# Query norms by one GpSimd power, two PSUM copies on VectorE, first scores ahead of the transposes

## The chip, the cores and the metric

The kernel runs on one core of a Trainium2 chip. Its engines work side by side, each through its own list of instructions in order, and wait for each other with semaphores: TensorE (PE in the rows; PEld is its loading of weights), VectorE (DVE), ScalarE (ACT), GpSimd (POOL) and SyncE (SP, which starts transfers). The metric is the time of one execution on the device in microseconds (us), less is better. The kernel before took 439.07 us as the median of three runs (434.05, 439.07 and 440.31).

## The reference, cut to what matters

16 batch entries of 128 rows by 128 columns go through an attention layer and then a mixture of experts; both are in float32.

```
xn = ln(x, g_norm)
q = (xn @ Wq)                       # 16 heads of 64
k, v = split(xn @ Wkv)              # one head, shared by the 16; a null key and value in front
q = l2norm(q) * q_scale ; k = l2norm(k) * k_scale
sim = q @ k^T * 8 + attn_bias       # 128 x 129 for each head, causal
out = softmax(sim) @ v
y = ln(out @ Wout, g_out)
x + shared_expert(y) + sum over the 2 best of 7 experts of weight * expert(y)
```

`l2norm` divides each query of 64 numbers by its length, so a batch entry needs 16 reciprocal roots for each of its 128 rows.

## The kernel before, in words

The program has three stretches. Up to about 46 us it loads, normalises the rows, makes the keys and values and turns the first expert weights. From 46 to 276 us the attention runs. From there on, the experts run over tiles of 128 rows: 16 tiles of the shared expert, then 38 of the routed ones, whose rows are sorted by transfers that GpSimd issues.

The attention is a pipeline over batch entries, written by hand: every engine runs `step(t)` for t = 0 to 18, and at step t different parts of it belong to the entries t, t-1, t-2 and t-3. No planner sets the order. It is the order of the calls at the end of each engine's `step`, and `on(k)` drops a call where entry t-k does not exist. An entry has 16 heads in four chunks of four, and its 1024 query columns are two halves. At step t:

- TensorE projects both halves of the queries of entry t (`queries`, L1310), multiplies queries by keys for entry t-1 (`scores` 0 to 3, L1293), transposes the softmax weights of entry t-2 (`turn_p`, L1330) and multiplies them by the values (`mix`, L1346; chunk 3 of entry t-3 comes in step t), and projects entry t-3 (`project`, L1358). It also sums the squares of entry t's queries (`sum_squares`) and transposes the sums (`turn_sums`). All its products are recorded on L1181 and all its transposes on L1178, since two helpers issue them.
- ScalarE copies both halves of the queries out of PSUM (`keep_q`, L657), squares them (L666), takes the exponentials of entry t-1 (L675), copies the transposed weights (`keep_pT`, L690) and both halves of the mixed heads (`keep_oT`, L702).
- VectorE adds bias and mask to the scores, scales them by the reciprocal norms `rn` (L1007) and takes the maxima (L1011); that is one `scores` call for each chunk. It inverts the softmax sums (`invert`, L1019), copies the projected rows (L1024), and at the end of its step makes the reciprocal roots of entry t (`norms`, L1029: one guard on L1041, then 11 small dependent instructions on L805 to L811). In steps 0 and 1 it also splits the weights of four late experts (`low_expert`, L911), each after ScalarE has copied them; TensorE turns an expert's third matrix only after that. In step 14 it makes the roots of 12 entries' layer norm (`root_y`), in steps 15 and 16 it applies them (`scale_y`).
- GpSimd adds the mask to the bias (`add_mask`, L485) and scales the softmax weights (`norm_p`, L494). Its step t serves entries t-2 and t-3, so it runs about one step behind.

The reading of `rn` is guarded once for each entry:

```
                        if c == 0:
                            dve.wait_ge(rnorm_made, t)
```

and `project` waits for both copied halves of the mixed heads, one on either side of the order that this document follows:

```
                        pe.wait_ge(oT_kept, 2 * (t - 2))
```

Of the kernel before, what the change touches and what calls it, by code (L numbers as in the profile page):

```python
# [26 lines left out]
def adaln_ffn_kernel(nc: bass.Bass, x, cond, mask, g_norm, wq, wkv, q_scale, k_scale, null_bias, w0, b0, g0,  # L27
# [22 lines left out]
    CHAIN = 11  # L50
    CONSTS = 23
# [23 lines left out]
    with ctx:  # L75
# [3 lines left out]
        def sem(name):  # L79
            return ctx.enter_context(nc.semaphore(name))  # L80
# [64 lines left out]
        norm_in = sb("norm_in", [P, 2, 32])  # L145
# [7 lines left out]
        ints = sb("ints", [P, 2, H], I32)  # L153
        pT = sb("pT", [P, 2, HC * P])
# [12 lines left out]
        def rows_in_tile(tile, n):  # L167
# [74 lines left out]
        q_made, q_kept, q_squared, sumsq_made, rnorm_step, rnorm_made = (sem(n) for n in (  # L242
            "q_made", "q_kept", "q_squared", "sumsq_made", "rnorm_step", "rnorm_made"))
        biasm_made, scored, biased, maxed, exped, inv_made, p_normed = (sem(n) for n in (
            "biasm_made", "scored", "biased", "maxed", "exped", "inv_made", "p_normed"))
        p_turned, p_kept, pn_turned, pn_kept, mixed, oT_kept, y_made, y_kept = (sem(n) for n in (
            "p_turned", "p_kept", "pn_turned", "pn_kept", "mixed", "oT_kept", "y_made", "y_kept"))
# [159 lines left out]
        def _(pool):  # L407
# [38 lines left out]
            nc.gpsimd.memset(warm[:, :], 0.0).then_inc(const_made, 1)  # L446
            nc.gpsimd.memset(dest_ring[:, :], 0).then_inc(const_made, 1)
# [30 lines left out]
            def step(t, p, on):  # L478
# [16 lines left out]

                norm_p(2, 3)
# [78 lines left out]
        def _(act):  # L575
# [73 lines left out]
            def step(t, p, on):  # L649
                q = 1 - p  # L650

                def keep_q(c):
                    if on(0):
                        half = slice(c * HALF * P, (c + 1) * HALF * P)
                        act.wait_ge(q_made, 2 * t + c + 1)
                        need(act, scored, NCH * (t - 2) + 2 * c + 2)
                        nc.scalar.activation(qT[:, p, half].rearrange("p (k s) -> p k s", k=HALF),  # L657
                                             bank[4][:, :].rearrange("p (k s) -> p k s", k=HALF)[:, :, ::-1], ACT.Copy).then_inc(q_kept, 1)
# [38 lines left out]
                def keep_oT(g, back):  # L697
                    if on(back):
                        b = t - back
                        act.wait_ge(mixed, NCH * b + 2 * (g + 1))  # L700
                        need(act, y_made, b - 1)
                        nc.scalar.activation(oT[:, b % 2, g * HALF * P:(g + 1) * HALF * P].rearrange("p (k s) -> p k s", k=HALF),  # L702
                                             bank[6][:, :].rearrange("p (k s) -> p k s", k=HALF)[:, :, ::-1], ACT.Copy).then_inc(oT_kept, 1)
# [12 lines left out]
                keep_q(1)  # L716
# [14 lines left out]
                keep_oT(0, 2)  # L731
# [60 lines left out]
        def _(dve):  # L792
# [194 lines left out]
            def step(t, p, on):  # L987
                q = 1 - p

                def scores(c):  # L990
                    if on(1):
# [17 lines left out]
                        last.then_inc(biased, 1)  # L1009
                        dve.wait_ge(biased, n + 1)  # L1010
# [18 lines left out]
                def norms():  # L1029
                    if on(0):  # L1030
                        links = 0

                        def link(ins):
                            nonlocal links
                            links += 1
                            ins.then_inc(rnorm_step, 1)
                            dve.wait_ge(rnorm_step, CHAIN * t + links)
# [3 lines left out]
                        link(nc.vector.tensor_scalar(norm_in[:, 0, 0:H].rearrange("p (i j r) -> p i j r", j=GROUPS, r=2),  # L1041
                                                     sums.rearrange("p j (i r) -> p i j r", r=2), NORM_GUARD_SQ, None, ALU.max))
# [11 lines left out]
                if t == NB + 2:  # L1054
                    choose(0)
# [460 lines left out]
```

## Time and profile before

| | |
|---|---|
| runs shown | 434.05, 439.07, 440.31 us; median 439.07 |
| the profiled execution | 439.24 us, of which its span is 437.5 us |
| PE busy in the span | 358.7 us (82%), 2921 instructions |
| DVE, ACT, POOL busy | 291.3 (67%), 280.4 (64%), 228.6 us (52%) |
| mean granted TensorE clock | 0.921 of full speed |

### The profile page before, as it was taken

The page shows a single profiled execution, that of the slowest core. Times are in us where ns is not written, and L with a number is a line of the kernel's source. Part 1 is how long each engine was busy: PE and PEld are TensorE (multiplying, and loading weights), DVE is VectorE, ACT ScalarE, POOL GpSimd, SP SyncE. Part 2 cuts the span into 40 slices and gives each one's busy share as a digit, 9 for nine tenths or more (in the row PEclk, how much of TensorE's full clock was granted, in tenths as well). Part 3 has the DMA queues.
Part 4 walks back from the last instruction along what each step waited for, and adds up shares of the span by engine and source line. Part 5 has one row for each costly group of instructions (what it writes and reads, how often), then busy time and mean ns, then how long its engine had stood idle before and what let it go on. Part 6 is the DMA issues. An engine that isn't in the chain of part 4 may idle for free. (4 is left out here: it accounts for less than half of the span.)

```text
span 437.5 us, 10182 instructions
## 1 busy us (share of the span) xinstructions
PE 358.7 (82%) x2921; PEld 296.7 (68%) x2922; DVE 291.3 (67%) x1144; ACT 280.4 (64%) x935; POOL 228.6 (52%) x253
## 2 busy tenths in 40 slices
PE   0286776999999999999997979497939999989930
PEld 0285655677777777777775646397939999989930
DVE  2839385888888888888889873657514555555614
ACT  1384694999999999999996592364514444444510
POOL 5024843677777666676673360276740344444430
PEclk9996995999999999999998786769978999999985
DMA  7717299990000000000000000011121212122118
GB/s 209 220 33 198 69 208 199 187 161 1 1 1 1 3 1 1 3 1 2 2 1 2 2 0 1 6 56 51 49 58 31 62 49 60 49 60 58 32 25 269
DMA packets 39478, 26.54 MB, mean 61 GB/s; under 512 B 4464, under 2 KB 37130, under 8 KB 39438
## 3 DMA queue, kind: packets, MB, share of 16 engines
q1 hardware_dynamic: 33680, 19.55, 21.0%
q0 software_dynamic: 2240, 4.23, 2.8%
q10 hardware_dynamic: 3518, 2.26, 1.8%
q8 instruction: 20, 0.33, 0.3%
q14 instruction: 20, 0.16, 0.1%
HBM read 12.89 MB, written 13.54 MB: 60 GB/s over the span
## 5 line engine op out<-in xcount | busy, mean ns | idle before, releaser
L675 ACT ACTIVATE p_space<-p_space,low 128x129 f32<-128x129 f32 x256 | 99.0, 392 | 6.4 <-DVE low L1011 6.4
L494 POOL TENSOR_TENSOR p_space<-p_space,inv 128x516 f32<-128x516 f32 x64 | 66.9, 1047 | 66.2 <-DVE inv L1019 66.2
L1007 DVE SCALAR_TENSOR_TENSOR p_space<-bank,rn,biasm_space 128x129 f32<-128x129 f32 x256 | 72.0, 344 | 22.3 <-PE bank L1181 22.0
L485 POOL TENSOR_TENSOR biasm_space<-bias,madd 128x516 f32<-128x516 f32 x64 | 75.5, 1190 | 7.2 <-DVE p_space L1007 7.1
L536 POOL DMA_INDIRECT result_rows<-oT_space,dest_ring x38 | 37.3, 983 | 62.8 <-DVE dest_ring L1147 62.8
L760 ACT ACTIVATE biasm_space<-bank 128x384 f32<-128x384 f32 x54 | 26.5, 491 | 53.7 <-PE bank L1178 53.7
L1178 PE MATMUL bank<-ident,p_space 128*128 128x128 f32 (+1 forms) x272 | 48.4, 297 | 2.4 <-POOL p_space L494 2.1
L675 ACT ACTIVATION_READ_ACCUMULATOR p_space<-p_space,low 128x1 f32 x256 | 48.6, 190 | 0.0
L1181 PE MATMUL bank<-DT,biasm_space 128*128 (+1 forms) x324 | 46.3, 280 | 1.3 <-ACT biasm_space L760 1.3
L1181 PE MATMUL bank<-GH,yh 128*128 (+1 forms) x108 | 41.2, 382 | 6.7 <-DVE yl L1118 6.7
L690 ACT ACTIVATE pT<-bank 128x512 f32<-128x512 f32 x64 | 37.3, 582 | 14.0 <-PE bank L1181 12.9
L1011 DVE TENSOR_REDUCE low<-p_space 128x4 f32<-128x516 f32 x64 | 44.2, 691 | 2.2
L1181 PEld LDWEIGHTS bank<-DT,biasm_space 128*128 128x128 f32 x324 | 44.1, 196 | 1.9 <-issue 1.8
L1181 PE MATMUL bank<-pT,V 128*64 128x256 f32 x256 | 44.3, 430 | 0.1
L1181 PEld LDWEIGHTS bank<-KB,q_space 64*128 64x128 f32 x512 | 33.4, 192 | 15.7 <-issue 10.1
L1181 PE MATMUL bank<-KB,q_space 64*128 64x129 f32 x512 | 42.7, 297 | 1.1 <-DVE p_space L1007 1.1
L1178 PEld LDWEIGHTS bank<-ident,p_space 128*128 128x128 f32 (+1 forms) x272 | 31.2, 146 | 12.7 <-issue 4.9
L1181 PE MATMUL bank<-xnT,wq_sb 128*128 128x128 f32 x256 | 36.3, 286 | 1.5 <-ACT sq L666 1.5
L1181 PEld LDWEIGHTS bank<-xnT,wq_sb 128*128 128x128 f32 x256 | 31.9, 196 | 7.2 <-issue 5.2
L1181 PE MATMUL bank<-GH,yl 128*128 (+1 forms) x108 | 36.2, 335 | 0.0
L1181 PE MATMUL bank<-GL,yh 128*128 (+1 forms) x108 | 36.1, 334 | 0.0
L1118 DVE TENSOR_TENSOR yl<-bank,yh 128x128 fp32r<-128x128 f32 x38 | 11.1, 292 | 35.1 <-ACT yh L771 35.1
(217 smaller groups left out, 702.4 us busy)
## 6 DMA issues: line engine op xcount, KB each, us to landing
sent_rows<-fill_row SPq DMA_DIRECT2D x2, 1950.0 KB, 24.4
sent_rows<-fill_row SPq DMA_DIRECT2D x2, 1885.0 KB, 20.5
q_space<-sent_rows SPq DMA_DIRECT2D x38, 65.0 KB, 1.8
xs<-in_x_dram SPq DMA_DIRECT2D x4, 256.0 KB, 6.3
bias<-bias_rows SPq DMA_DIRECT2D x1, 1024.0 KB, 5.8
xnT<-result_rows ACTq DMA_DIRECT2D x4, 256.0 KB, 6.2
xn<-result_rows SPq DMA_DIRECT2D x4, 256.0 KB, 5.3
out_dram<-xs SPq DMA_DIRECT2D x4, 256.0 KB, 2.4
```

The lines of the kernel that those rows point to most:

```text
L485: nc.gpsimd.tensor_tensor(biasm[:, b % 2, heads, :], bias[:, heads, :], madd[:, b:b + 1, :].to_broadcast([P, HC, KEYS]), ALU.add).then_inc ...
L494: nc.gpsimd.tensor_tensor(v, v, spread(inv[:, b % 2, heads], KEYS), ALU.mult).then_inc(p_normed, 1)
L536: nc.gpsimd.indirect_dma_start(out=result_dram[:, :], out_offset=bass.IndirectOffsetOnAxis(ap=dest_ring[:, m:m + 1], axis=0), in_=result[: ...
L675: last = nc.scalar.activation(v, v, ACT.Exp, bias=low[:, b % 2, h:h + 1], accum_out=den[:, b % 2, h:h + 1])
L690: nc.scalar.activation(pT[:, c % 2, :], bank[turned_bank(t, c)][:, :], ACT.Copy).then_inc(p_kept, 1)
L760: nc.scalar.activation(hT[:, (m - 3) % 2, :], bank[4 + (m - 3) % 2][0:IC, 0:ICH * P], ACT.Copy).then_inc(hT_kept, 1)
L1007: last = nc.vector.scalar_tensor_tensor(Pb[:, q, h, :], src, rn[:, q, h:h + 1], biasm[:, q, h, :], ALU.mult, ALU.add)
L1011: nc.vector.tensor_reduce(low[:, q, c * HC:(c + 1) * HC], Pb[:, q, c * HC:(c + 1) * HC, :], AX_X, ALU.max, negate=True).then_inc(maxed, 1)
L1118: nc.vector.tensor_tensor(yl[:, m % 2, :], src, yh[:, m % 2, :].bitcast(F32), ALU.subtract).then_inc(yl_made, 1)
L1178: return nc.tensor.transpose(out, in_, ident[0:n, 0:n])
L1181: return nc.tensor.matmul(out, a, b, start=start, stop=stop, skip_group_check=True)
```

## The change

It does three things. The chain of 11 instructions on VectorE becomes one instruction on GpSimd, a power with the exponent -0.5 held in a small tile; VectorE keeps the guard, now between the last chunk's bias and its maximum. The copies of the first half of the queries and of the second half of the mixed heads move from ScalarE to VectorE; the semaphores `q_kept` and `oT_kept` are split in two accordingly. On TensorE, the scores of chunk 0 stand directly behind the first half of the queries, ahead of the transposes of chunk 0 and the mixing of chunk 3.

```diff
@@ gpsimd: step @@
+                def root_norms():
+                    if on(2):
+                        pool.wait_ge(sums_guarded, t - 1)
+                        nc.gpsimd.tensor_tensor(rn[:, p, :], norm_in[:, :], minus_half[:, :], ALU.pow).then_inc(rnorm_made, 1)
+
+                root_norms()
                 norm_p(2, 3)
                 add_mask(2, 2)
@@ scalar: step @@
                 def square_q(c):
                     if on(0):
                         half = slice(c * HALF * P, (c + 1) * HALF * P)
+                        if c == 0:
+                            act.wait_ge(q0_kept, t + 1)
...
-                keep_q(0)
                 keep_pT(0)
                 square_q(0)
-                keep_oT(1, 3)
                 if t != NB + 1:
                     exp(3, 2)
...
                 keep_pT(1)
-                keep_q(1)
+                keep_q()
                 square_q(1)
@@ vector: step @@
+                def keep_q():
+                    if on(0):
+                        dve.wait_ge(q_made, 2 * t + 1)
+                        need(dve, scored, NCH * (t - 2) + 2)
+                        nc.vector.tensor_copy(qT[:, p, 0:HALF * P].rearrange("p (k s) -> p k s", k=HALF),
+                                              bank[4][:, :].rearrange("p (k s) -> p k s", k=HALF)[:, :, ::-1]).then_inc(q0_kept, 1)
+
+                def keep_oT():
+                    if on(3):
+                        b = t - 3
+                        dve.wait_ge(mixed, NCH * b + 4)
+                        need(dve, y_made, b - 1)
+                        nc.vector.tensor_copy(oT[:, q, HALF * P:2 * HALF * P].rearrange("p (k s) -> p k s", k=HALF),
+                                              bank[6][:, :].rearrange("p (k s) -> p k s", k=HALF)[:, :, ::-1]).then_inc(oT1_kept, 1)
+
                 def scores(c):
...
                         last.then_inc(biased, 1)
+                        if c == NCH - 1:
+                            guard_sums()
                         dve.wait_ge(biased, n + 1)
...
-                def norms():
+                def guard_sums():
                     if on(0):
...
                         dve.wait_ge(sums_turned, t + 1)
...
+                        nc.vector.tensor_scalar(norm_in[:, :].rearrange("p (i j r) -> p i j r", j=GROUPS, r=2),
+                                                sums.rearrange("p j (i r) -> p i j r", r=2), NORM_GUARD_SQ, None, ALU.max).then_inc(sums_guarded, 1)
+
+                keep_q()
                 scores(0)
+                if t != NB + 2:
+                    keep_oT()
                 scores(1)
                 invert(3, 2)
...
                 scores(3)
                 if t == 1:
                     invert(1, 1)
-                norms()
                 if t < 2:
                     low_expert(LATE[2 * t + 1])
@@ tensor: step @@
                         need(pe, q_squared, 2 * t + c)
+                        if c == 1:
+                            pe.wait_ge(q0_kept, t + 1)
...
-                        pe.wait_ge(oT_kept, 2 * (t - 2))
+                        pe.wait_ge(oT0_kept, t - 2)
+                        pe.wait_ge(oT1_kept, t - 2)
...
                 queries(0)
+                scores(0, 1)
                 turn_p(0)
                 mix(3, 3)
-                scores(0, 1)
                 scores(1, 1)
                 turn_p(1)
```

TensorE, from the first half of the queries to the projection of one full step, before (the products with `xnT` are queries, with `KB` scores, with `pT` the mixing, with `wo_sb` the projection; the transposes read `p_space`):

```order
L1181 MATMUL bank<-xnT,wq_sb 128x128 x4
L1178 MATMUL bank<-ident,p_space 128x128 x4
L1181 MATMUL bank<-pT,V 64x256 x2
L1181 MATMUL bank<-KB,q_space 128x129 x8
L1178 MATMUL bank<-ident,p_space 128x128 x4
L1181 MATMUL bank<-xnT,wq_sb 128x128 x4
L1181 MATMUL bank<-wo_sb,oT_space 128x128 x8
```

The same place of the changed kernel:

```order
L1200 MATMUL bank<-xnT,wq_sb 128x128 x4
L1200 MATMUL bank<-KB,q_space 128x129 x4
L1197 MATMUL bank<-ident,p_space 128x128 x4
L1200 MATMUL bank<-pT,V 64x256 x2
L1200 MATMUL bank<-KB,q_space 128x129 x4
L1197 MATMUL bank<-ident,p_space 128x128 x4
L1200 MATMUL bank<-xnT,wq_sb 128x128 x4
L1200 MATMUL bank<-wo_sb,oT_space 128x128 x8
```

The eight products of chunks 0 and 1 stood together; the four of chunk 0 now stand between queries and transposes, so there are eight groups where there were seven.

VectorE, from the last chunk of one full step to the second chunk of the next, in the changed kernel (before, the rows of L1059 to L1045 were the guard, the chain of 11 and the inversion, and the two copies were not there):

```order
L1031 SCALAR_TENSOR_TENSOR p_space<-bank,rn,biasm_space 128x129 x4
L1059 TENSOR_SCALAR norm_in<-bank 128x16
L1037 TENSOR_REDUCE low<-p_space 128x4
L1045 RECIPROCAL inv<-den 128x4
L1001 COPY q_space<-bank 128x512
L1031 SCALAR_TENSOR_TENSOR p_space<-bank,rn,biasm_space 128x129 x4
L1037 TENSOR_REDUCE low<-p_space 128x4
L1009 COPY oT_space<-bank 128x512
L1031 SCALAR_TENSOR_TENSOR p_space<-bank,rn,biasm_space 128x129 x4
```

The query copy stands ahead of chunk 0 and the copy of the mixed heads behind it, both in VectorE's own order.

## Rows read from the trace of the kernel before

**Rows 1.** Busy time by stretch: us, then each engine's busy us, granted clock, DMA

```profile
150.00:170.00 20.00, 20.00 (x201) 14.24 (x200) 16.18 (x66) 18.91 (x72) 13.90 (x13) 1.00 0.01 2
238.30:245.10 6.80, 6.12 (x40) 3.70 (x42) 5.04 (x21) 5.18 (x23) 4.20 (x4) 0.50 0.00 1
```

**Rows 2.** Waits from 110 to 220: who <- whom, us in total, times, longest

```profile
DVE p_space L1007 <- PE bank L1181: 11.7, 18, 0.8
ACT pT L690 <- PE bank L1181: 4.2, 9, 0.5
```

**Rows 3.** TensorE in order of time, one full step: start us, us, instructions

```profile
154.62 1.16 PE L1181 MATMUL bank<-xnT,wq_sb 128*128 128x128 f32 x8
155.61 0.60 PE L1178 MATMUL bank<-ident,p_space 128*128 128x128 f32 x4
...
156.72 1.16 PE L1181 MATMUL bank<-KB,q_space 64*128 64x129 f32 x16
157.82 0.66 PE L1178 MATMUL bank<-ident,p_space 128*128 128x128 f32 x4
158.31 1.06 PE L1181 MATMUL bank<-xnT,wq_sb 128*128 128x128 f32 x8
159.20 1.95 PE L1181 MATMUL bank<-wo_sb,oT_space 128*128 128x128 f32 x16
...
162.67 0.72 PE L1181 MATMUL bank<-KB,q_space 64*128 64x129 f32 x8
163.31 0.65 PE L1181 MATMUL bank<-pT,V 128*64 128x256 f32 x4
...
166.65 1.16 PE L1181 MATMUL bank<-xnT,wq_sb 128*128 128x128 f32 x8
```

**Rows 4.** TensorE in order of time, step 1, where scores follow queries

```profile
53.92 1.08 PE L1181 MATMUL bank<-xnT,wq_sb 128*128 128x128 f32 x8
54.94 1.16 PE L1181 MATMUL bank<-KB,q_space 64*128 64x129 f32 x16
```

**Rows 5.** VectorE in order of time, end of one full step and start of the next

```profile
155.75 0.17 DVE L805 TENSOR_TENSOR norm_in<-norm_in,ints 128x16 int32<-128x16 int32 x1
...
157.84 0.18 DVE L811 SCALAR_TENSOR_TENSOR rn<-norm_in,rn 128x16 f32<-128x16 f32 x1
...
158.12 1.13 DVE L1007 SCALAR_TENSOR_TENSOR p_space<-bank,rn,biasm_space 128x129 f32<-128x129 f32 x4
...
159.89 1.12 DVE L1007 SCALAR_TENSOR_TENSOR p_space<-bank,rn,biasm_space 128x129 f32<-128x129 f32 x4
```

**Rows 6.** VectorE, 128 by 512 out of PSUM, on L884: ns least/median/most

```profile
L884 DVE TENSOR_TENSOR biasm_space<-bank,stat x4: 679/680/683, 38.4 to 40.2; 128x512 f32<-128x512 f32 x4
```

**Rows 7.** ScalarE in order of time, one copy of half the mixed heads

```profile
157.29 0.59 ACT L702 ACTIVATE oT_space<-bank 128x512 f32<-128x512 f32 x1
```

**Rows 8.** GpSimd in order of time, its idle time in one full step

```profile
158.18 1.05 POOL L494 TENSOR_TENSOR p_space<-p_space,inv 128x516 f32<-128x516 f32 x1 [2.97 <-DVE inv L1019]
```

**Rows 9.** VectorE, ScalarE and TensorE in order of time, end of step 1

```profile
65.80 0.14 DVE L1041 TENSOR_SCALAR norm_in<-bank 128x16 f32<-128x16 f32 x1
...
69.05 1.07 DVE L911 SCALAR_TENSOR_TENSOR GL<-bank,gocol,GH 128x352 fp32r<-128x352 f32 x2
...
65.55 0.99 ACT L563 ACTIVATE GH<-bank,gocol 128x352 fp32r<-128x352 f32 x2
...
69.68 0.92 PE L1178 MATMUL bank<-ident,o_space 128*128 128x128 f32 x3 [4.01 <-DVE GL L911]
```

**Rows 10.** VectorE and TensorE in order of time, steps 14 and 15

```profile
230.44 1.05 DVE L922 TENSOR_SCALAR stat<-stat 128x12 f32<-128x12 f32 x1
...
234.79 1.13 DVE L1007 SCALAR_TENSOR_TENSOR p_space<-bank,rn,biasm_space 128x129 f32<-128x129 f32 x4
...
236.07 0.72 PE L1181 MATMUL bank<-KB,q_space 64*128 64x129 f32 x8 [1.11 <-DVE p_space L1007]
...
238.98 1.08 PE L1181 MATMUL bank<-sq,hsel 128*32 128x128 f32 x16 [1.61 <-issue]
```

More of the change, by code:

```diff
@@ L241, in adaln_ffn_kernel @@
             "expert_turned", "expert_kept", "expert_split", "expert_low", "expert_down"))
[L242 to L243 removed]
+        q_made, q0_kept, q1_kept, q_squared, sumsq_made, sums_guarded, rnorm_made = (sem(n) for n in (
+            "q_made", "q0_kept", "q1_kept", "q_squared", "sumsq_made", "sums_guarded", "rnorm_made"))
         biasm_made, scored, biased, maxed, exped, inv_made, p_normed = (sem(n) for n in (
             "biasm_made", "scored", "biased", "maxed", "exped", "inv_made", "p_normed"))
[L246 to L247 removed]
+        p_turned, p_kept, pn_turned, pn_kept, mixed, oT0_kept, oT1_kept, y_made, y_kept = (sem(n) for n in (
+            "p_turned", "p_kept", "pn_turned", "pn_kept", "mixed", "oT0_kept", "oT1_kept", "y_made", "y_kept"))
         yh_made, yl_made, gate_made, up_made, silu_made, h_made, h_turned, hT_kept, down_made, down_kept, fin_made = (
@@ L695, in keep_sums @@
                         nc.scalar.activation(sums_sb[:, :], bank[7][:, 0:P], ACT.Copy).then_inc(sums_kept, 1)
[L697 to L700, printed above, removed]
+                def keep_oT():
+                    if on(2):
+                        b = t - 2
+                        act.wait_ge(mixed, NCH * b + 2)
                         need(act, y_made, b - 1)
-                        nc.scalar.activation(oT[:, b % 2, g * HALF * P:(g + 1) * HALF * P].rearrange("p (k s) -> p k s", k=HALF),
-                                             bank[6][:, :].rearrange("p (k s) -> p k s", k=HALF)[:, :, ::-1], ACT.Copy).then_inc(oT_kept, 1)
+                        nc.scalar.activation(oT[:, p, 0:HALF * P].rearrange("p (k s) -> p k s", k=HALF),
+                                             bank[6][:, :].rearrange("p (k s) -> p k s", k=HALF)[:, :, ::-1], ACT.Copy).then_inc(oT0_kept, 1)
                 if t == NB + 1:
                     exp(3, 2)
-                keep_q(0)
                 keep_pT(0)
                 square_q(0)
-                keep_oT(1, 3)
                 if t != NB + 1:
@@ L988, in step, with keep_q, keep_oT @@
                 q = 1 - p
+                def keep_q():
+                    if on(0):
[3 more added lines that the diff above has]
+                                              bank[4][:, :].rearrange("p (k s) -> p k s", k=HALF)[:, :, ::-1]).then_inc(q0_kept, 1)
+                def keep_oT():
+                    if on(3):
[4 more added lines that the diff above has]
+                                              bank[6][:, :].rearrange("p (k s) -> p k s", k=HALF)[:, :, ::-1]).then_inc(oT1_kept, 1)
                 def scores(c):
+                    if c == NCH - 1 and not on(1):
+                        guard_sums()
                     if on(1):
@@ L1055, in step @@
                     choose(0)
+                    keep_oT()
                 keep_y()
```

40 lines of the change are left out of this document (16 added, 24 removed).

## The prediction

> **What bounds the kernel now.** I read the page's slices first, then the stretches, then each engine's list over one full step. Between 110 and 225 us nothing but the attention pipeline runs, and in a stretch of 20 us [rows 1] TensorE is shown busy for all 20 at the full clock, ScalarE for 18.91, VectorE for 16.18 and GpSimd for 13.90. Two engines are thus candidates. The waits decide [rows 2]: over nine steps VectorE waits 11.7 us for TensorE, 1.3 in each step, and ScalarE waits 4.2 us for it, 0.47 in each. TensorE's products wait for nobody there. Its list repeats every 12.03 us to the hundredth (154.62 to 166.65 [rows 3]). So TensorE sets the step, by its own instructions and by what stands between them.
>
> What stands between them is seen in the starts of its groups. Eight products of scores that stand together take 1.10 us until the next group starts (156.72 to 157.82), and four alone take 0.64 (162.67 to 163.31) [rows 3]. Twice 0.64 is 1.28: a boundary to a group of another shape costs 0.18 us more than going on in the same shape. A boundary between like shapes is free: the second half of the queries, with 128 by 128 operands on either side, takes 0.89 (158.31 to 159.20), and in step 1, where scores follow the queries directly, it takes 1.02 [rows 4]. That is a break of 0.13 at the exit, seen at exactly the seam that the change makes.
>
> Outside the full steps TensorE does wait. At the end of step 1 it idles 4.01 us for VectorE's split of an expert's weights, and VectorE comes to that split only after its chain of small instructions (65.80 to 69.05) [rows 9]. In step 15 it idles 1.11 and 1.61 us, since VectorE is late from the layer norm roots (230.44 to 234.79) [rows 10]; a stretch at half clock follows [rows 1].
>
> **The change, part by part.** The sum is made against the profiled execution, 439.24 us, which is the median of the runs shown to within 0.2 us; the lowest of those runs, 434.05, shows that 5 us lie between executions.
>
> *Steps 2 to 15, TensorE's order.* Queries, transposes, mixing, eight scores, transposes become queries, four scores, transposes, mixing, four scores, transposes. Lost are the seam between queries and transposes, which is free now (0.99 us from 154.62 to 155.61 [rows 3]), and the one inside the eight scores. That is two breaks of 0.18, or 0.36 us in each of 14 steps: +5.0 us. With the 0.13 of the exit alone it is 3.6, the low end; I take 0.18, which contains the entry of the next group as well.
>
> *Steps 2 to 15, VectorE and ScalarE.* VectorE loses 11 instructions, from 155.75 to the end of the one at 157.84: 2.3 us [rows 5]. It gains two copies of 128 by 512 out of PSUM, at most 0.68 us each by another instruction of that shape [rows 6]. ScalarE loses two such copies, 0.59 each [rows 7]. I cost all of this at nothing: these engines wait for TensorE, by 1.3 and 0.47 us a step [rows 2], and will wait longer. If that cover were gone, the step would be theirs. The Trainium skill (Perfetto Trace Analysis, Identifying the Most-Contended Engine) speaks against this reading: busy time of matmuls says little of how full TensorE is, and the busy share of its weight loads should be used instead. That share is 14.24 of 20 us here [rows 1], under ScalarE's 18.91, and by that rule ScalarE would be the engine to relieve and the sum would be that of the second rival below. The waits of rows 2 speak for my reading.
>
> The copies bring new waits. The query copy stands in VectorE's order ahead of chunk 0; ScalarE's square of that half waits for it, and TensorE's second half of queries for the square. The copy of the mixed heads stands behind chunk 0, and the projection waits for it. In a full step, counted from its first product: guard done at about 0.5, maximum 0.64 [rows 5], inversion 0.2 behind ScalarE's exponentials, query copy to 2.05, chunk 0 to 3.8 (1.77 from 158.12 to 159.89 [rows 5]), the other copy to 4.5. The projection is due at 4.58 (159.20 less 154.62 [rows 3]) plus the 0.36 of the new breaks, 4.94. So it fits, with 0.4 us to spare.
>
> *The power on GpSimd.* No row shows one. Below, it could cost what VectorE needs for an instruction of that size, 0.17 us; above, what VectorE's 11 passes take, 2.3 us, if GpSimd works through as many [rows 5]. I take 1.0, between them. GpSimd has an idle gap of 2.97 us just there [rows 8], so it displaces nothing. VectorE needs the result some 1.5 us after the guard (maximum, inversion and query copy lie between), and 0.4 more pass before TensorE feels it: a power under about 1.8 us costs nothing.
>
> *Steps 0 and 1.* Without the chain, the split at 69.05 starts when ScalarE's copy of the first of the two matrices is there, at about 66.1 (65.55 plus half of 0.99) [rows 9]. TensorE's transposes at 69.68 come 2.95 us sooner: -3.0. They run slowly (0.92 us for three, against 0.60 for four at full clock [rows 3, 9]); if full speed returns sooner, up to 1.5 us more is won, and if GpSimd's power or the query copy delays the chunks of step 1, one is lost: -2 to -4.5.
>
> *Steps 14 to 17.* The root chain of step 14 starts 2.3 us sooner but now has the query copy of step 15 behind it: 230.44 to 234.79 becomes about 228.1 to 232.5, the copy ends at 233.1 and ScalarE's square at 233.7. Step 15 starts at 226.8 (six steps of 12.03 after 154.62), its second half of queries is due at 230.85 and waits 2.85 us. The projection, then due at 234.6, waits 0.95 more for chunk 0 and the second copy (233.1 + 1.77 + 0.68). That is 3.8 us of waiting in place of 1.11 + 1.61 [rows 10]: +1.1. The later steps, where VectorE is the late engine, get a copy of up to 0.68 more in steps 16 and 17, and lose the last chain. With a stretch of half clock more or less, worth up to 1.7 us by the 3.4 lost in 6.8 [rows 1], the range is -1 to +3.
>
> The experts behind only shift. Sum: 439.24 + 5.0 - 3.0 + 1.1 = **442.3 us**, by its own bounds 435 to 448.
>
> **The rivals.**
> 1. *The power is slow* (other side). Beyond 1.8 us each further microsecond reaches TensorE through `rn`, chunk 0, the second copy and the projection, in 14 steps. Three microseconds give 1.2 x 14 = 17 more, 459. It is over 2% slower from a power of 2.2 us on. For it: no row bounds the power, and 11 instructions are replaced by one that has to do as much. Against: 16 elements a row. 0.15.
> 2. *ScalarE is the bound*, and TensorE only looks full, as the page's rule has it. Then each step loses up to 1.18 us (two of 0.59 [rows 7]), 14 of them 16.5: 439.24 - 16.5 - 3.0 + 1.1 = 421. For it: 18.91 of 20. Against: ScalarE's 0.47 of waiting in each step and VectorE's 1.3, both for TensorE. 0.04.
> 3. *The copies come late on VectorE*, 0.3 us beyond the projection's due time in each step: +4.2, 446.5. For it: only 0.4 to spare. Against: 0.68 is the dearer row. 0.12.
> 4. *The breaks cost nothing* where weights can be loaded ahead: 442.3 - 5.0 = 437.3, and 436 if full clock comes back sooner. For it: the loads have room. Against: every shape boundary of rows 3 and 4 shows the break. 0.12.
>
> **How the numbers follow.** The forecast holds 0.57. A measurement of this kernel tells about 2%, 8.8 us, from no change: under 430.3 lie rival 2 and a little of rival 4, 0.06; over 447.9 nearly all of rival 1 and the edge of rival 3, 0.17; within it the rest, 0.77. The range takes in rivals 3 and 4 and the beginning of rival 1: 433 to 452.
>
> **What would show it.** Right: full steps of about 12.4 us with TensorE's products still waiting for nobody; a group of four scores behind the queries with a break on either side; the wait for the split at the end of step 1 down to about 1 us; VectorE and ScalarE idle longer; a wait of TensorE for ScalarE's square in step 15. Wrong: full steps under 12.03 (rivals 2, 4); a wait in front of each projection (3), or VectorE waiting for GpSimd ahead of chunk 0 (1).

## The result

The changed kernel takes 460.32 us (median of 10 runs, 457.16 to 463.77) against 439.16 us before (10 runs, 434.05 to 440.31): a ratio of 1.049 with a 95% interval of 1.045 to 1.054. It is 21 us slower. The forecast was 442.3 us with a range of 433 to 452. What came is its first rival, the slow power, which had a chance of 0.15 and a price of 459 us for a power of 3 us, and on top of it a loss at the end of the attention that no rival had.

The profiled execution has a span of 459.7 us, against 437.5. Three starts on TensorE split these 22.2 us: step 2 begins at 67.79 (before: 70.39), step 15 at 243.35 (before: 226.84), and from there to the end of the span it takes 216.3 us (before: 210.6). So the first stretch gained 2.6 us, the 13 steps 2 to 14 lost 19.1, and the rest lost 5.7.

### The profile page after: what moved, and what is told of

Its sections match the earlier page's. It is cut to its first block and busy times, and to the rows that moved or that the text cites. A ratio compares the mean times of both kernels' runs of the same rounds, so it can differ in the third digit from the quotient of the medians.

```text
span 459.7 us, 10070 instructions
## 1 busy us (share of the span) xinstructions
PE 370.5 (81%) x2921; PEld 302.7 (66%) x2922; DVE 277.5 (60%) x1000; ACT 267.1 (58%) x903; POOL 275.2 (60%) x270
## 5 line engine op out<-in xcount | busy, mean ns | idle before, releaser
L500 POOL TENSOR_TENSOR rn<-norm_in,minus_half 128x16 f32<-128x16 f32 x16 | 46.6, 2913 | 7.4 <-DVE norm_in L1059 7.4
L684 ACT ACTIVATION_READ_ACCUMULATOR p_space<-p_space,low 128x1 f32 x256 | 49.7, 194 | 0.0
L1200 PE MATMUL bank<-KB,q_space 64*128 64x129 f32 x512 | 47.9, 308 | 0.0
L1200 PE MATMUL bank<-wo_sb,oT_space 128*128 128x128 f32 x256 | 35.0, 294 | 14.7 <-issue 14.7
L1200 PEld LDWEIGHTS bank<-KB,q_space 64*128 64x128 f32 x512 | 35.3, 196 | 17.1 <-issue 15.4
L1200 PEld LDWEIGHTS bank<-wo_sb,oT_space 128*128 128x128 f32 x256 | 32.5, 206 | 17.9 <-issue 17.9
L1200 PE MATMUL bank<-xnT,wq_sb 128*128 128x128 f32 x256 | 37.8, 294 | 4.4 <-ACT sq L675 4.4
L1200 PEld LDWEIGHTS bank<-xnT,wq_sb 128*128 128x128 f32 x256 | 33.3, 203 | 10.0 <-issue 5.0
L1197 PEld LDWEIGHTS bank<-ident,p_space 128*128 128x128 f32 (+1 forms) x272 | 30.1, 145 | 11.5 <-issue 6.0
```

The lines of the kernel that those rows point to most:

```text
L500: nc.gpsimd.tensor_tensor(rn[:, p, :], norm_in[:, :], minus_half[:, :], ALU.pow).then_inc(rnorm_made, 1)
L684: last = nc.scalar.activation(v, v, ACT.Exp, bias=low[:, b % 2, h:h + 1], accum_out=den[:, b % 2, h:h + 1])
L1197: return nc.tensor.transpose(out, in_, ident[0:n, 0:n])
L1200: return nc.tensor.matmul(out, a, b, start=start, stop=stop, skip_group_check=True)
```

## The profile after

From the page of the changed kernel: busy time by engine; then two groups of instructions, as line, engine, operation and count, then busy us and mean ns of one, then the idle time just before them and who ended most of it.

```profile
PE 370.5 (81%) x2921; PEld 302.7 (66%) x2922; DVE 277.5 (60%) x1000; ACT 267.1 (58%) x903; POOL 275.2 (60%) x270
...
L500 POOL TENSOR_TENSOR rn<-norm_in,minus_half 128x16 f32<-128x16 f32 x16 | 46.6, 2913 | 7.4 <-DVE norm_in L1059 7.4
...
L1200 PE MATMUL bank<-wo_sb,oT_space 128*128 128x128 f32 x256 | 35.0, 294 | 14.7 <-issue 14.7
```

The power takes 2.91 us each of 16 times. That is above the upper bound of 2.3 us that the prediction had, where one instruction was held against VectorE's 11. The 46.6 us lie on GpSimd, which had room for them. But TensorE, which waited for nobody in the full steps, now stands idle for 14.7 us in front of the projections, summed over the whole span.

The waits of the same stretch as [rows 2], 110 to 220 us: who waits for whom, us in total, times, longest.

```profile
ACT pT L699 <- PE bank L1200: 13.6, 8, 1.7
DVE p_space L1031 <- PE bank L1200: 13.1, 16, 1.2
DVE p_space L1031 <- POOL rn L500: 11.9, 9, 1.3
...
PE bank L1200 <- issue: 7.3, 8, 0.9
```

The third line is new: VectorE's bias of chunk 0 waits 1.3 us for the power in each step. The last is new too, 0.9 us in each step, and it names no culprit ("issue"). It has to be found in the order of time. The stretch of [rows 1], 150 to 170 us, now shows TensorE busy for 18.19 us of 20, at full clock:

```profile
150.00:170.00 20.00, 18.19 (x168) 13.77 (x166) 14.39 (x44) 16.05 (x62) 16.95 (x13) 1.00 0.00 1
```

TensorE over one full step in order of time (start us, us, instructions; in brackets the idle time before), to be laid beside [rows 3], and then VectorE and GpSimd in the same step, beside [rows 5, 8]:

```profile
162.18 1.16 PE L1200 MATMUL bank<-xnT,wq_sb 128*128 128x128 f32 x8
163.27 0.72 PE L1200 MATMUL bank<-KB,q_space 64*128 64x129 f32 x8
163.92 0.66 PE L1197 MATMUL bank<-ident,p_space 128*128 128x128 f32 x4
164.50 0.65 PE L1200 MATMUL bank<-pT,V 128*64 128x256 f32 x4
165.09 0.72 PE L1200 MATMUL bank<-KB,q_space 64*128 64x129 f32 x8
165.73 0.66 PE L1197 MATMUL bank<-ident,p_space 128*128 128x128 f32 x4
166.22 1.06 PE L1200 MATMUL bank<-xnT,wq_sb 128*128 128x128 f32 x8
168.19 2.02 PE L1200 MATMUL bank<-wo_sb,oT_space 128*128 128x128 f32 x16 [0.91 <-issue]
...
162.40 0.16 DVE L1059 TENSOR_SCALAR norm_in<-bank 128x16 f32<-128x16 f32 x1
...
163.64 0.67 DVE L1001 COPY q_space<-bank 128x512 f32<-128x512 f32 x1
165.64 1.13 DVE L1031 SCALAR_TENSOR_TENSOR p_space<-bank,rn,biasm_space 128x129 f32<-128x129 f32 x4 [1.32 <-POOL rn L500]
166.80 0.69 DVE L1037 TENSOR_REDUCE low<-p_space 128x4 f32<-128x516 f32 x1
167.40 0.68 DVE L1009 COPY oT_space<-bank 128x512 f32<-128x512 f32 x1
...
162.63 2.91 POOL L500 TENSOR_TENSOR rn<-norm_in,minus_half 128x16 f32<-128x16 f32 x1 [0.61 <-DVE norm_in L1059]
```

The step takes 13.53 us in place of 12.04 (the next begins at 175.71). Two parts of that can be read here. From the first queries to the second it takes 4.04 us (162.18 to 166.22), where it was 3.69 (154.62 to 158.31 [rows 3]): 0.35 us, the two breaks. The projection would follow the queries after 0.89 us, at 167.11, and begins at 168.19: 1.1 us of waiting. What ends it is found by its end. The copy of the mixed heads ends at 167.40 + 0.68 = 168.08. It stands behind the maximum, that behind chunk 0, and chunk 0 starts at 165.64, just after the power's end at 165.54. So it is guard, power, chunk 0, maximum, copy, projection, one behind the other.

At the end of step 1, VectorE's split and TensorE's transposes (beside [rows 9]):

```profile
66.47 1.04 DVE L918 SCALAR_TENSOR_TENSOR GL<-bank,gocol,GH 128x352 fp32r<-128x352 f32 x2
...
67.08 0.92 PE L1197 MATMUL bank<-ident,o_space 128*128 128x128 f32 x3 [0.93 <-DVE GL L918]
```

The wait of 4.01 us has become 0.93.

Steps 15 and 16 (beside [rows 10]): TensorE's waits in front of the second queries and of two projections, ScalarE's square, VectorE and GpSimd, in order of time.

```profile
250.52 1.77 PE L1200 MATMUL bank<-xnT,wq_sb 128*128 128x128 f32 x8 [2.96 <-ACT sq L675]
252.29 2.98 PE L1200 MATMUL bank<-wo_sb,oT_space 128*128 128x128 f32 x16
...
266.78 2.69 PE L1200 MATMUL bank<-wo_sb,oT_space 128*128 128x128 f32 x16 [2.89 <-issue]
...
249.87 0.60 ACT L675 ACTIVATE sq<-bank 128x512 f32<-128x512 f32 x1 [3.49 <-DVE q_space L1001]
...
261.23 2.91 POOL L500 TENSOR_TENSOR rn<-norm_in,minus_half 128x16 f32<-128x16 f32 x1 [0.61 <-DVE norm_in L1059]
...
264.23 1.13 DVE L1031 SCALAR_TENSOR_TENSOR p_space<-bank,rn,biasm_space 128x129 f32<-128x129 f32 x4 [0.91 <-PE bank L1200]
...
265.99 0.68 DVE L1009 COPY oT_space<-bank 128x512 f32<-128x512 f32 x1
```

The stretch of 8 us that begins with the second of those projections (us, busy us of each engine, granted clock, DMA):

```profile
266.78:274.78 8.00, 8.00 (x40) 5.47 (x41) 3.60 (x15) 3.35 (x16) 3.24 (x3) 0.57 0.00 0
```

In step 15 ScalarE waits 3.49 us for VectorE's query copy, which stands behind the roots, and TensorE 2.96 for ScalarE. In step 16 it is the chain of the full steps again: the power ends at 264.14, chunk 0 starts at 264.23 (its row names TensorE, whose scores were long done), the copy ends at 266.67, and the projection starts at 266.78 after a wait of 2.89 us. The granted clock of these 8 us is 0.57, close to the lower of the two levels.

## The experiments

The theory at this point had three parts. The power is paid only through chunk 0 and the copy queued behind it. The two breaks cost 0.35 us a step wherever nothing else waits. The copies' places cost at the end of the attention. The rivals were: the costs simply add up; GpSimd is full; the copies are late anyway; ScalarE's relief is worth something. The times below are medians beside the kernel before on the same chip, as ratios with their 95% intervals. The table puts all profiled executions side by side. Its columns are worked out from the starts of TensorE's groups: the start of step 15, the length of a full step, and the time from the start of step 15 to the end of the span. Each row is one execution. The attention begins between 44.98 and 47.30 us in them, which the third column contains, and the last column goes up and down with the clock from one execution to the next; a difference of a few us there is to be read together with the medians.

| kernel | ratio to before | step 15 starts | full step | from there to the end |
|---|---|---|---|---|
| before | | 226.84 | 12.04 | 210.6 |
| changed | 1.049 (1.045 to 1.054) | 243.35 | 13.53 | 216.3 |
| e1 product for power | 1.017 (1.009 to 1.025) | 229.25 | 12.38 | 217.4 |
| e2 copy ahead of chunk 0 | 1.001 (0.997 to 1.005) | 228.55 | 12.38 | 207.3 |
| e3 TensorE's old order | 1.050 (1.041 to 1.059) | 243.34 | 13.53 | 218.5 |
| e4 power alone | 0.974 (0.967 to 0.982) | 224.58 | 12.09 | 202.2 |
| e5 power in halves | 1.013 (1.004 to 1.021) | 229.72 | 12.38 | 208.5 |
| e6 copy ahead, from step 15 | 1.035 (1.027 to 1.044) | 242.39 | 13.53 | 207.4 |
| e7 split ahead of chain | 0.991 (0.986 to 0.996) | 224.98 | 12.04 | 210.9 |
| e8 order alone | 1.007 (1.003 to 1.011) | 233.14 | 12.39 | 205.7 |
| e9 power and both copies | 0.989 (0.985 to 0.993) | 224.77 | 12.09 | 205.9 |
| e10 power and heads' copy | 0.977 (0.972 to 0.982) | 223.79 | 12.03 to 12.09 | 202.0 |
| e11 power alone, in halves | 0.972 (0.968 to 0.976) | 224.94 | 12.04 | 200.3 |

**e1, a product for the power** (the kernel then leaves out the reciprocal root).

```diff
-            nc.gpsimd.memset(minus_half[:, :], -0.5).then_inc(const_made, 1)
+            nc.gpsimd.memset(minus_half[:, :], 0.002).then_inc(const_made, 1)
...
-                        nc.gpsimd.tensor_tensor(rn[:, p, :], norm_in[:, :], minus_half[:, :], ALU.pow).then_inc(rnorm_made, 1)
+                        nc.gpsimd.tensor_tensor(rn[:, p, :], norm_in[:, :], minus_half[:, :], ALU.mult).then_inc(rnorm_made, 1)
```

> The changed kernel with GpSimd's power replaced by one product of the same tiles (the guarded sum times 0.002 stands in for the reciprocal root; nothing else is changed). Theory: the power's 2.91 us is the whole difference to the forecast. With a product of under 1 us in its place VectorE's chunk 0 waits no longer for GpSimd, the idle time of 0.9 to 1.2 us in front of each projection goes, full steps fall from 13.53 to 12.39 us (12.04 plus two breaks), and the time to 442 to 445 us. Rival (the two copies on VectorE are late anyway): the idle time in front of the projection stays at over half its size, steps of 13 us, 452 us or more.

Measured: 447.6 us, full steps of 12.38. GpSimd's group of the product:

```profile
L500 POOL TENSOR_TENSOR rn<-norm_in,minus_half 128x16 f32<-128x16 f32 x16 | 3.5, 221 | 7.4 <-DVE norm_in L1059 7.4
```

From the end of step 15 into step 16, VectorE's scaling of four entries, its copy, and TensorE's projection, in order of time:

```profile
248.73 2.71 DVE L934 TENSOR_SCALAR xn<-xn,stat 128x128 f32<-128x128 f32 x4
...
253.11 0.68 DVE L1009 COPY oT_space<-bank 128x512 f32<-128x512 f32 x1
...
253.89 2.79 PE L1200 MATMUL bank<-wo_sb,oT_space 128*128 128x128 f32 x16 [3.51 <-issue]
```

The 8 us from that projection on, by engine:

```profile
253.89:261.89 8.00, 8.00 (x40) 5.48 (x41) 3.49 (x15) 3.25 (x16) 3.23 (x3) 0.57 0.01 2
```

The steps went as the theory said: the power is the whole of the wait in the full steps. VectorE's copy of the mixed heads now ends 4.49 us after the step's first product (159.44 less 154.95); the prediction had 4.5, with the projection due at 4.94. The time did not come down to 442 to 445, because the end of the attention stayed as long as in the changed kernel (217.4 us). There the slow power was not needed for the loss: with the cheap product the four scalings take 2.71 us and hold up chunk 0 and the copy, and the projection waits 3.51 us. The clock behind it is 0.57, as in the changed kernel.

**e2, the copy ahead of chunk 0.**

```diff
                 keep_q()
-                scores(0)
                 if t != NB + 2:
                     keep_oT()
+                scores(0)
                 scores(1)
```

> The changed kernel, with the copy of the mixed heads moved ahead of chunk 0 in VectorE's order; the power stays. Theory: TensorE feels the power only because the projection waits for a copy that is queued behind chunk 0. The copy then ends some 3.65 us after the step's start, before the projection is due at 4.94, so full steps fall to 12.4 to 12.6 us and the time to 443 to 447 us with a power that is as slow as before. Rival (GpSimd is full: a power of 2.91, four products of 1.05 and four sums of 1.19 are 11.9 us of a step): steps stay at 13 us or more, 453 us or more.

Measured: 438.74 us, below what was expected, since the end of the attention is shorter (207.3 us, against 216.3 in the changed kernel); full steps of 12.38. TensorE's projection in a full step and those of steps 15 and 16 in order of time:

```profile
159.19 1.95 PE L1200 MATMUL bank<-wo_sb,oT_space 128*128 128x128 f32 x16
...
235.72 1.16 PE L1200 MATMUL bank<-xnT,wq_sb 128*128 128x128 f32 x8 [2.96 <-ACT sq L675]
236.71 1.95 PE L1200 MATMUL bank<-wo_sb,oT_space 128*128 128x128 f32 x16
...
247.41 2.02 PE L1200 MATMUL bank<-wo_sb,oT_space 128*128 128x128 f32 x16
```

The power is as slow as before (2914 ns), and TensorE does not feel it any more. The wait in step 16 is gone as well, and behind it the clock is full. One exchange of two lines is worth some 21 us here. Only the query copy's wait in step 15 is left.

**e3, TensorE's old order.**

```diff
                 queries(0)
-                scores(0, 1)
                 turn_p(0)
                 mix(3, 3)
+                scores(0, 1)
                 scores(1, 1)
```

> The changed kernel with TensorE's old order (chunk 0 behind the mixing, with chunk 1). Theory: the step of 13.53 us is a loop that leaves TensorE at the last chunk's scores (guard, power, chunk 0, copy) and comes back at the projection. The two breaks lie ahead of the projection, outside that loop, beside its wait: without them the wait grows by 0.35 us and the steps stay at 13.4 to 13.6 us, 458 to 461 us. Rival (the costs add up): steps of 13.18 us, 455 us or less.

Measured: 461.84 us, steps of 13.53. In the step that begins at 162.16 the second queries start at 165.86, and the projection again at 168.17 (this view ends at 169 us, in the middle of it):

```profile
165.86 1.06 PE L1200 MATMUL bank<-xnT,wq_sb 128*128 128x128 f32 x8
168.17 1.02 PE L1200 MATMUL bank<-wo_sb,oT_space 128*128 128x128 f32 x7 [1.26 <-issue]
```

The wait is 0.34 us longer (168.17 less 165.86 + 0.89 is 1.42, against 1.08), which is what the two breaks had taken. They cost nothing in the changed kernel's full steps, because they run while the projection's operand is late. Of the 1.49 us by which the step grew, all is the power's loop; the costs do not add up.

**e4, the power alone** (copies and TensorE's order as before).

```diff
+                def root_norms():
+                    if on(2):
+                        pool.wait_ge(sums_guarded, t - 1)
+                        nc.gpsimd.tensor_tensor(rn[:, p, :], norm_in[:, :], minus_half[:, :], ALU.pow).then_inc(rnorm_made, 1)
...
-                norms()
```

> The kernel before with only the power: the guard between the last chunk's bias and its maximum, and one power on GpSimd in place of VectorE's 11 instructions; both copies on ScalarE and TensorE's order as before. Theory: nothing that TensorE waits for is queued close behind chunk 0, so 2.91 us are hidden, full steps stay at 12.04 to 12.1 us, and the 2.6 us won by the end of step 1 remain: 436 to 438 us. Rival (a power of 2.91 us costs a microsecond a step wherever it stands, or GpSimd with 11.9 us of work in a step is the bound): steps of 12.5 us or more, 446 us or more.

Measured: 428.3 us, 11 us less than before and some 8 less than expected. The waits of VectorE from 110 to 220:

```profile
DVE p_space L1016 <- POOL rn L500: 31.3, 9, 3.5
```

The second ten us from the start of step 15, of which a stretch ran at a clock of 0.50 before [rows 1]:

```profile
234.58:244.58 10.00, 9.70 (x84) 6.77 (x84) 7.97 (x28) 8.54 (x37) 8.30 (x7) 1.00 0.01 2
```

VectorE waits 3.5 us for the power in each step, more than in the changed kernel, and the steps are 12.09 us: a long wait of an engine that is not the bound. What was not expected is the end, 202.2 us in place of 210.6. VectorE is through with the layer norm's roots 4.4 us after the start of step 15 (228.94), where it took 7.8 (234.68), so TensorE has no wait of 1.11 and 1.61 there, and keeps the full clock. Two things make VectorE earlier: the 11 instructions are gone, and of the first two of the roots one now overlaps only the end of a GpSimd product and the other runs beside the power, where before both ran beside a product and a sum and took 1.05 [rows 10] and 1.11. VectorE's roots here, first two and last:

```profile
226.23 0.45 DVE L929 TENSOR_SCALAR stat<-stat 128x12 f32<-128x12 f32 x1
226.72 0.17 DVE L812 TENSOR_TENSOR stat<-stat,ints 128x12 int32<-128x12 int32 x1
...
228.77 0.17 DVE L818 SCALAR_TENSOR_TENSOR stat<-stat 128x12 f32<-128x12 f32 x1
```

**e5, the power in two halves.**

```diff
-                        nc.gpsimd.tensor_tensor(rn[:, p, :], norm_in[:, :], minus_half[:, :], ALU.pow).then_inc(rnorm_made, 1)
+                        for k in range(2):
+                            heads = slice(k * H // 2, (k + 1) * H // 2)
+                            nc.gpsimd.tensor_tensor(rn[:, p, heads], norm_in[:, heads], minus_half[:, heads], ALU.pow).then_inc(rnorm_made, 1)
...
-                        if c == 0:
-                            dve.wait_ge(rnorm_made, t)
+                        if c % 2 == 0:
+                            dve.wait_ge(rnorm_made, 2 * t - 1 + c // 2)
```

> The changed kernel with the power in two instructions of 8 columns, for heads 0 to 7 and 8 to 15, and chunk 0 waiting for the first alone. Theory (GpSimd's power is paid by the column, 2.91 us for 16): each half takes about 1.46 us, below the 1.8 us that are hidden, so TensorE waits no more in front of the projection and full steps fall from 13.53 to 12.38 us, 446 to 449 us in all, as with the cheap product. Rival (the price is by the instruction): halves of 2.5 us or more, 5 us and more for both, GpSimd becomes the bound with about 14 us of work in a step, 465 us or more.

Measured: 442.48 us, full steps of 12.38. GpSimd's group:

```profile
L502 POOL TENSOR_TENSOR rn<-norm_in,minus_half 128x8 f32<-128x8 f32 x32 | 52.2, 1646 | 6.5 <-DVE norm_in L1061 6.5
```

Step 16's projection in order of time, and then the 8 us from there on, by engine:

```profile
253.10 2.02 PE L1202 MATMUL bank<-wo_sb,oT_space 128*128 128x128 f32 x16 [1.89 <-issue]
```

```profile
253.10:261.10 8.00, 7.81 (x63) 5.35 (x63) 5.96 (x21) 5.28 (x24) 5.17 (x5) 1.00 0.01 2
```

Eight columns take 1.65 us and sixteen 2.91, so the second eight cost 1.27 us, or 0.16 a column; if every column costs the same, 0.38 us come on top of each instruction. A power of 1.65 us is hidden in the full steps, one of 2.91 costs 1.1: the point of 1.8 us from which the prediction let it count lies between, and 2.91 less 1.1 is 1.8. The end of the attention was shorter than expected: the wait of step 16 is 1.89 us, and the full clock holds behind it, where it fell behind 2.89 and 3.51.

**e6, the copy ahead of chunk 0 from step 15 on.**

```diff
                 keep_q()
+                if NB - 1 <= t < NB + 2:
+                    keep_oT()
                 scores(0)
-                if t != NB + 2:
+                if t < NB - 1:
                     keep_oT()
```

> The changed kernel, with the copy of the mixed heads ahead of chunk 0 in steps 15 and 16 alone. Theory: the copy's place behind chunk 0 costs in two ways, 1.15 us in each full step through the power, and 8 to 10 us in steps 15 to 17, where VectorE is late anyway, through the projections and the half clock that follows their waits. Full steps then stay at 13.53 us, and from the start of step 15 to the last projection it takes 46 to 48 us in place of 54.6: 451 to 454 us. Rival (the end of the attention is late because of the power or of the query copy): 53 us or more there, 458 us or more.

Measured: 452.05 us, full steps of 13.53, and from the start of step 15 to the end 207.4 us in place of 216.3; to the last projection, at 286.48, it is 44.1, less than the 46 to 48 expected. In the changed kernel that stretch is 52.8 us (243.35 to 296.18), not the 54.6 of the expectation. The edit takes in step 17 as well. The copy's place in steps 15 to 17 is worth 8.9 us between these two executions, and 8.3 between the medians.

**e7, the split ahead of the chain, in the kernel before.**

```diff
-                norms()
                 if t < 2:
                     low_expert(LATE[2 * t + 1])
+                norms()
```

> The kernel before with one thing moved: in steps 0 and 1 VectorE splits the late expert's matrices ahead of its chain of 11 small instructions, which stays. Theory: what the changed kernel wins by the end of step 1 comes from nothing but the chain standing in front of the split; step 1 falls from 16.47 to about 13.9 us, nothing else moves, 436 to 437 us. Rival (the chain, now later, holds up chunk 0 of step 2): the gain comes back in step 2, 438.5 to 440 us.

Measured: 433.73 us, with the wait for the split at 0.94 us, as in the changed kernel. Step 15 starts 1.9 us sooner, but 1.2 of that is the attention's earlier start (44.98, before 46.22). Step 1 falls from 16.47 us to 15.23, not to 13.9, while in the changed kernel it takes 13.88. So the move wins half of what the theory said. The rival's mechanism is there, a step sooner than it said: in step 0 the split waits for ScalarE's copy, the chain comes behind it, and chunk 0 of step 1 starts 4.0 us after that step's first product (57.04 less 53.04) in place of 2.8 (56.72 less 53.92), held up by the chain. The median gained 5.2 us, more than all this: in these ten executions the time goes with the mean granted clock, from 431.6 to 432.0 us at 0.947 to 437.65 at 0.920 (the profiled one). What part of the median's gain comes from the edit is not shown.

**e8, TensorE's order alone.**

```diff
                 queries(0)
+                scores(0, 1)
                 turn_p(0)
                 mix(3, 3)
-                scores(0, 1)
                 scores(1, 1)
```

> The kernel before with only TensorE's order of the changed kernel (chunk 0's scores directly behind the first half of the queries). Theory: two breaks of 0.18 us a step, full steps of 12.38 to 12.40 us, 443 to 445.5 us. Rival (chunk 0 being ready sooner helps VectorE and ScalarE, most of all in steps 15 to 17, and gives it back): 441 us or less with the same full steps.

Measured: 441.32 us. The full steps are 12.39, so the breaks cost the 0.35 us that the prediction gave them, and step 15 starts 6.3 us later (1.0 of it because the attention starts later, at 47.22). But the rest is 4.9 us shorter than before. TensorE's waits in step 15 are 0.75 and 1.61 us, and the clock stays full behind them, where before a stretch of 6.8 us at half clock followed [rows 1], worth some 3.4 us. The theory was right in the steps; the sum comes out next to the rival's 441.

**e9, the power and both copies ahead of chunk 0, old order** (shown against e4, the order of VectorE's step alone).

```diff
+                keep_q()
+                if t != NB + 2:
+                    keep_oT()
                 scores(0)
                 scores(1)
```

> The kernel with the power alone, plus both copies on VectorE ahead of chunk 0; TensorE's old order. Theory: ScalarE is not what TensorE waits for, so relieving it gains nothing; full steps stay at 12.05 to 12.1 us. In step 15 the query copy stands behind the layer norm's roots, TensorE waits some 3 us for ScalarE's square of that half, and the time from there to the last projection becomes 43 to 46 us in place of 38.7: 432 to 436 us, against 428.3 for the power alone. Rival (ScalarE's relief is worth something once the other waits are gone): 427 us or less.

Measured: 433.15 us. ScalarE loses two copies of 0.59 us in each step, and the steps stay at the 12.09 of e4. In step 15 TensorE waits 1.91 us for the square, which waits 2.88 for the query copy behind the roots. The copies gain nothing and cost some 5 us.

**e10, only the copy of the mixed heads added to the power** (again against e4).

```diff
+                if t != NB + 2:
+                    keep_oT()
                 scores(0)
                 scores(1)
```

> The kernel with the power alone, plus the copy of the mixed heads on VectorE ahead of chunk 0; the query copy stays on ScalarE, TensorE's order is the old one. Theory: of the two copies it is the query copy that costs in step 15. Without it there is no wait for the square, full steps are 12.05 to 12.1 us and the time is 428 to 431 us. Rival (the other copy, behind the roots in step 15 and behind the scaling of rows in step 16, holds up the projection as much): 433 us or more.

Measured: 428.07 us, the same as for the power alone. So of the two it is the query copy that costs, by its place behind the roots in step 15, and the other copy costs nothing where it stands ahead of chunk 0.

**e11, the power alone, in halves** (the edit of e5 on e4).

> The kernel with the power alone, the power in two halves of 8 columns (1.65 us each). Theory: with one power GpSimd has 4 x 1.05 + 4 x 1.19 + 2.91 = 11.87 us of work in a step of 12.09 and is next to being the bound, since the steps grew from 12.04; two halves make it 12.25, and the steps become 12.25 to 12.45 us, 3 to 5 us more in all: 431 to 433 us. Rival (the power's result is what is late, VectorE waits 3.5 us for it in each step): chunk 0 comes 1.27 us sooner, steps go back to 12.04 us, 428 us or less.

Measured: 426.81 us, 2.8% under the kernel before. It is the lowest median, though its interval overlaps those of e4 and e10. The theory fell. The steps went back to 12.04, although GpSimd is now busy nearly throughout, in the stretch from 110 to 220 (us, PE, PEld, DVE, ACT, POOL, clock, DMA):

```profile
110.00:220.00 110.00, 110.00 (x1059) 82.24 (x1058) 76.51 (x259) 105.14 (x403) 109.50 (x94) 1.00 0.01 2
```

VectorE's waits for the power are down from 31.3 to 3.1 us; chunk 0 now waits for its scores. My sum of GpSimd's work was too high, since its rows overlap by some 0.04 us: from start to start the products take 1.01 us and the sums 1.15, where the rows say 1.05 and 1.19. With 3.21 for the two halves that is 11.85 us in a step, under the 12.04. In e4, where GpSimd still idled 0.55 us in each step, the step was thus a loop of the power's result and not of GpSimd's work.

## Why the prediction was wrong

*The step that failed is the price of the power.* It was taken as 1.0 us between 0.17 and 2.3. It is 2.91. The upper bound was no bound: it counted VectorE's passes and set GpSimd's single instruction equal to them, and no row of the trace before showed a power on GpSimd at all. With such an operation the range should have been left open upwards. The sum did not even carry its own upper bound: a power of 2.3 us would have added 7 us by the prediction's price (0.5 in each of 14 steps). And its bounds of 435 and 448 do not follow from its terms, which give 437.3 and 445.2.

*The mechanism of rival 1 was right, and its price too.* The prediction let each microsecond beyond 1.8 reach TensorE through `rn`, chunk 0, the second copy and the projection. For 2.91 that is 1.1 us in a step, and 1.1 were measured. The 13 steps 2 to 14 lost 19.1 us: 4.6 to the breaks and 14.5 to the wait. e1, e2 and e5 take the wait away in three ways and leave 12.38 us each.

*The breaks* were forecast at 0.36 us and are 0.35 (e8, e1, e2). In the changed kernel itself they lie beside the wait (e3), so that without them the loss would have been the same 19.1. The prediction's point of 1.8 us already contains their 0.36, since it takes the projection as due at 4.94, so its price for the changed kernel comes out right. What it did not say is that taking the breaks out would win nothing once the power is slow.

*The end of step 1*: -3.0 forecast, -2.6 measured (16.47 to 13.88 us for the step).

*Steps 14 to 17* were the second miss: +1.1 us forecast with bounds of -1 and +3, 5.7 measured from the start of step 15 on, all of it ahead of the last projection, which comes after 52.8 us in place of 46.7. The first part was foreseen, a wait of 2.85 us for the square: 2.96. The further 0.95 in front of that step's projection did not come; the projection follows the queries at once (252.29). What was not foreseen is step 16, where the copy behind chunk 0 holds up the projection by 2.89 us and the clock falls behind it. I had given these steps only the copy's own 0.68 us. e6 shows that the copy's place is worth 8.9 us there, and e4 that the power by itself gains 8.4 (both in one execution each): these steps swing by more than the terms that I had argued about.

*Rival 2, ScalarE as the bound*, is out: e1 and e8 have TensorE's same order, ScalarE has two copies of 0.59 us less to do in e1, and the steps are 12.38 and 12.39. e9 points the same way, but its step is held at 12.09 by the power's loop, as in e4. *Rival 3* happened only in so far as the power makes the copy late; the copy alone is in time (e1: steps of 12.38). *Rival 4* is out by e8.

## What to carry to other kernels

An instruction that appears in no trace has no upper bound from another engine's instructions; where the forecast turns at a threshold, the chance must follow how little is known of the price. Here a slow result cost only through what was queued behind its first reader: look for who waits on the instruction after that reader, and move it ahead, as the exchange of two lines in e2 did. Where two additions lie on parallel paths into the same wait, their costs do not add.

## What was not expected of the hardware

GpSimd's power is slow by the column (e5), where a product of the same 128 by 16 took 0.22 us (e1). And VectorE keeps its pace beside it, where it does not beside GpSimd's large products and sums. Both in one stretch of the changed kernel, VectorE's last roots of the layer norm and GpSimd beside them:

```profile
246.44 0.17 DVE L817 SCALAR_TENSOR_TENSOR stat<-stat 128x12 f32<-128x12 f32 x1
...
246.84 0.92 DVE L816 TENSOR_TENSOR stat<-stat 128x12 f32<-128x12 f32 x1
247.79 1.10 DVE L817 SCALAR_TENSOR_TENSOR stat<-stat 128x12 f32<-128x12 f32 x1
248.94 0.17 DVE L818 SCALAR_TENSOR_TENSOR stat<-stat 128x12 f32<-128x12 f32 x1
...
243.81 2.91 POOL L500 TENSOR_TENSOR rn<-norm_in,minus_half 128x16 f32<-128x16 f32 x1 [0.61 <-DVE norm_in L1059]
246.69 1.05 POOL L495 TENSOR_TENSOR p_space<-p_space,inv 128x516 f32<-128x516 f32 x1
247.69 1.18 POOL L486 TENSOR_TENSOR biasm_space<-bias,madd 128x516 f32<-128x516 f32 x1
```

Eight of the small instructions, from 245.00 to the row at 246.44, run at 0.17 us each inside the power, and all but the first read two operands from SBUF. Of the ones behind it two take 0.92 and 1.10, and each ends when the large product or sum beside it does. The scaling of four entries goes the same way: 1.09 us beside the power, 2.71 beside the others (e1). The Trainium skill (SBUF — State Buffer, "SBUF: two separate sides") says that VectorE and GpSimd share one pair of ports, and that of a VectorE instruction with two SBUF inputs and a GpSimd instruction that reads SBUF the one that starts first holds it for its whole length. The large product and the sum agree with that, to 0.02 us; the power, in whose 2.91 us VectorE is not stopped, does not, and the measurement decides.

The clock at the end of the attention is not settled. In front of step 16's projection TensorE stood idle for 2.89 us (changed), 3.51 (e1), 1.89 (e5) and not at all (e2); the 8 us behind had a granted clock of 0.57, 0.57, 1.00 and 1.00. But in front of step 15's second queries the same wait of 2.96 us was followed by a projection of 2.98 us in the changed kernel and of 1.95 in e2, and in e9 a wait of 1.91 by one of 3.48. So the length of the wait alone does not decide. What does stays open; between executions of one kernel the clock goes with some 5 us (e7).
